# Attention's weighted sums: one burst of 32 matmul records for each set of eight tiles, in place of four bursts of eight

### What does this kernel compute?

```python
q = split_heads(x @ Wq + bq); k = split_heads(x @ Wk + bk); v = split_heads(x @ Wv + bv)
scores = jnp.einsum('bhqd,bhkd->bhqk', q, k) / np.float32(np.sqrt(HD))
scores = jnp.where(adj[:, None, :, :] > 0, scores, jnp.float32(NEG))
attn = jax.nn.softmax(scores, axis=-1)
out = jnp.einsum('bhqk,bhkd->bhqd', attn, v)
out = out.transpose(0, 2, 1, 3).reshape(b, n, D_OUT)
return out @ Wo + bo
```

### What was edited?

The weighted sums of a set are issued in one iteration, 8p + 14 (8p + 12 for the last set): all four key blocks one after another, behind one group of waits, with the same matmuls on the same data. The reciprocal sums' transposes of iteration 8p + 14 still stand ahead of them. A set has 16 matmuls in the source and 32 in the trace, before and after.

```diff
     for p in range(SETS):
-        if 0 <= (k := i - SET_TILES * p - (13 if p < SETS - 1 else 12)) < NB:
-            return p, k
+        if i - SET_TILES * p == (14 if p < SETS - 1 else 12):
+            return p, tuple(range(NB))
     return None
...
                         if outputs_at(i):
-                            p, k = outputs_at(i)
+                            p, ks = outputs_at(i)
                             s, g, b, _ = tile_of(SET_TILES * p)
-                            if k == 0:
...
+                            for signal_pT, by_vector in ((act_pT, False), (dve_pT, True)):
...
+                            pe.wait_ge(*dve_v.at(it, (s, 1), 1 - s))
...
+                                pe.wait_ge(*dve_attn.at(it, p - 1))
-                            for j in range(GH):
-                                h = g * GH + j
-                                last = pe.matmul(OUT_T[j * HD:(j + 1) * HD, b * P:(b + 2) * P],
-                                                 VN[s][:, k, h * HD:(h + 1) * HD], PT[:, p % 2, j, k, :],
-                                                 start=k == 0, stop=k == NB - 1)
-                            if k == NB - 1:
-                                last.then_inc(*pe_av.step(p))
+                            for k in ks:
+                                for j in range(GH):
+                                    h = g * GH + j
+                                    last = pe.matmul(OUT_T[j * HD:(j + 1) * HD, b * P:(b + 2) * P],
+                                                     VN[s][:, k, h * HD:(h + 1) * HD], PT[:, p % 2, j, k, :],
+                                                     start=k == 0, stop=k == NB - 1)
+                            last.then_inc(*pe_av.step(p))
```

More of the change, by code:

```diff
@@ L966, in _ @@
-                            for j in range(GH):
-                                h = g * GH + j
-                                last = pe.matmul(OUT_T[j * HD:(j + 1) * HD, b * P:(b + 2) * P],
-                                                 VN[s][:, k, h * HD:(h + 1) * HD], PT[:, p % 2, j, k, :],
-                                                 start=k == 0, stop=k == NB - 1)
-                            if k == NB - 1:
-                                last.then_inc(*pe_av.step(p))
+                            for signal_pT, by_vector in ((act_pT, False), (dve_pT, True)):
+                                pe.wait_ge(*signal_pT.at(it, max(
+                                    t for t in range(SET_TILES * p, SET_TILES * (p + 1))
+                                    if (t % SET_TILES in BY_VECTOR) == by_vector)))
@@ new lines, in _ @@
+                            pe.wait_ge(*dve_v.at(it, (s, 1), 1 - s))
+                            if p == 0:
+                                if it > 1:
+                                    pe.wait_ge(*dve_pre.at(it, (1, NB - 1), 1))
+                            else:
+                                pe.wait_ge(*dve_attn.at(it, p - 1))
[5 more added lines that the diff above has]
+                                                     start=k == 0, stop=k == NB - 1)
```

### What did one profiled run look like?

How to read it: one execution, slowest core, us unless ns; L and a number is a source line. 1 busy time by engine, 2 the same in 40 slices (tenths; PEclk the granted TensorE clock), 3 DMA queues, 4 the chain that set the end, 5 groups by cost and what they waited for, 6 DMA issues and landing times.

```text
span 496.6 us, 8377 instructions; the slowest of 8 cores (489.0 to 496.6 us)
## 1 busy us (share of the span) xinstructions
PE 454.8 (92%) x2978; PEld 358.8 (72%) x2978; DVE 358.6 (72%) x841; ACT 305.4 (61%) x625; POOL 115.3 (23%) x105
## 2 busy tenths in 40 slices
PE   7889999898999989999997799999899999999990
PEld 6666665566789767989886466666588877889870
DVE  5798888775588655587867988887756764667876
ACT  3459899974655227447574798998554443645642
POOL 1003001003652190120335500000339451002201
PEclk9799999999999999999998999999999999999996
DMA  7589789989200200005288185920600000000002
GB/s 184 181 209 253 204 254 209 230 248 290 98 1 1 65 0 1 0 2 191 66 224 253 53 238 146 236 105 1 221 14 1 0 0 1 1 1 1 1 0 84
DMA packets 29800, 52.98 MB, mean 107 GB/s; under 512 B 2032, under 2 KB 12400, under 8 KB 29680
## 3 DMA queue, kind: packets, MB, share of 16 engines
q1 hardware_dynamic: 29760, 52.45, 37.6%
HBM read 41.96 MB, written 14.68 MB: 114 GB/s over the span
## 4 chain that ended last, share of the span: by engine, by line
PE 70%; DVE 13%; ACT 5%; issue 5%; POOL 4%; DMA 2%; SPq 0%; POOLq 0%; DVEq 0%; ACTq 0%
PE bank L785 12%; PE bank L936 10%; PE bank L762 8%; PE bank L925 7%; PE bank L968 7%; PE bank L741 5%; PE bank L685 4%; PE bank L726 3%; PE bank L744 2%; PE bank L711 2%; PE bank L843 2%; PE bank L857 2%; DMA pT<-in_x_turned 2%; DVE stats L1349 2%; DVE masked L1547 2%
## 5 line engine op out<-in xcount | busy, mean ns | idle before, releaser
L1191 ACT ACTIVATE probs<-masked,nmax 128x512 f32<-128x512 f32 x128 | 91.6, 717 | 23.6 <-DVE nmax L1547 23.5
L1547 DVE CUSTOM_DVE_ANT_0 masked<-bank,mask 128x512 f32<-128x512 f32 x128 | 85.7, 686 | 28.2 <-PE bank L925 26.5
L936 PE MATMUL bank<-ident,probs 128*128 128x128 f32 x512 | 78.0, 275 | 7.3 <-ACT probs L1191 3.3
L936 PEld LDWEIGHTS bank<-ident,probs 128*128 128x128 f32 x512 | 59.8, 140 | 27.1 <-issue 14.3
L1426 DVE TENSOR_TENSOR hid_lo<-hid_z_cat,hid_hi 128x512 fp32r<-128x512 f32 x48 | 38.7, 808 | 41.4 <-ACT hid_z_cat L1098 31.1
L925 PE MATMUL bank<-stk 128*128 128x512 f32 x128 | 60.9, 478 | 4.6 <-issue 3.0
L1183 ACT ACTIVATE pT<-bank 128x512 f32<-128x512 f32 x80 | 46.7, 584 | 6.1 <-PE bank L936 4.6
L1090 ACT ACTIVATE hid_hi<-hid_z_cat,vectors 128x512 fp32r<-128x512 f32 x32 | 23.1, 723 | 32.4 <-PE bank L785 31.7
L925 PEld LDWEIGHTS bank<-stk 128*128 128x128 f32 x128 | 24.1, 189 | 26.1 <-issue 13.1
L968 PE MATMUL bank<-pT,vn 128*32 128x256 f32 x512 | 40.1, 390 | 2.7 <-DVE ag L1589 2.7
L762 PE MATMUL bank<-stk,v_hi 128*128 128x512 f32 x128 | 41.4, 404 | 0.0
(11 more groups left out here) (175 smaller groups left out, 1074.5 us busy)
## 6 DMA issues: line engine op xcount, KB each, us to landing
stk<-qk_parts SPq DMA_DIRECT2D x56, 256.0 KB, 6.2
qk_parts<-adjT_raw SPq DMA_DIRECT2D x8, 512.0 KB, 5.4
adjT_raw<-in_adj_turned SPq DMA_DIRECT2D x4, 1024.0 KB, 9.9
v_lo<-whole_V SPq DMA_DIRECT2D x4, 1024.0 KB, 10.6
qk_parts<-pT SPq DMA_DIRECT2D x6, 512.0 KB, 6.0
probs<-in_adj SPq DMA_DIRECT2D x2, 1024.0 KB, 12.0
pT<-in_adj SPq DMA_DIRECT2D x2, 1024.0 KB, 13.5
res<-in_x SPq DMA_DIRECT2D x4, 512.0 KB, 11.0
```

The source lines that it names most:

```text
L936: last = pe.transpose(bank[:, k * P:(k + 1) * P], PR[:, t % PROBS, k * P:(k + 1) * P], ident[:, :])
L1191: act.activation(PR[:, i % PROBS, :], SM[:, i % MASKED, :], ACT.Exp, scale=-1.0, bias=NMAX[:, i % MASKED:i % MASKED + 1], accum_out=RS[:, ...
L1547: dve.tensor_tensor_reduce(SM[:, i % MASKED, :], banks[4 + i % SCORE_BANKS][:, :], MASK[s][:, b, :], -float(HD) ** -0.5, 3.0e38, ALU.add, ...
```

### How fast was the old version?

| what | value |
|---|---|
| median of 3 runs | 500.05 us (498.67 to 500.71) |
| the profiled execution's own time, and its span | 498.45 us, 496.6 us |
| spans of the 8 cores | 489.0 to 496.6 us |
| busy: TensorE, weight loads, VectorE, ScalarE | 92%, 72%, 72%, 61% of the span |
| exponential of one tile, ScalarE (line 1191) | 717 ns, 128 times |
| copy of one transposed tile, ScalarE (line 1183) | 584 ns, 80 times |
| mask and maximum of one tile, VectorE (line 1547) | 686 ns, 128 times |
| matmul records of the weighted sums (line 968) | 512, 390 ns of one on average |
| one output projection in the chain that ended last (line 726) | 1.93 us for 8 records |
| granted TensorE clock, 276 to 345 us | 1.00 |

### What happened to the run time?

New time over old: 1.0105, so slower.

With the one burst the kernel takes 505.26 us (504.06 to 506.87) against 500.38 before: a ratio of 1.0105, 95% interval 1.0074 to 1.0136. It became slower by about 5 us, where no change was forecast. The profiled execution has a span of 502.2 us (before 496.6). In some executions the cores of one die show a lower granted clock and the kernel takes longer; ratios and averages over cores leave these out and the medians of the experiments do not, so a ratio is not the quotient of its two medians.

A forecast was written before the change was run, and what follows sets the result against it. TensorE and ScalarE were both taken to come near setting the pace, with the chain through TensorE. Terms of +1.6, -2, +1.2 and -0.8 us summed to 0, so 500 us was predicted, range 494.5 to 506.

The forecast's parts named there:

- the sum: Whole kernel: plain sets +1.6 us, Q and K sets -2, output projection spans +1.2, stream ends -0.8, together 0.
- ScalarE running dry: Behind each burst: next exponential about 4.0 us later, ScalarE holding about 3.3 us of work, so starved 0.7 us a set.
- the starvation is eaten by the idle time there was before: Plain sets: 0.7 us starvation eats today's 0.65 us idle; eight sets lose about 0.2 us each, +1.6.
- The relief of TensorE: Attention streams: one burst entry and exit, not four; 0.9 us less TensorE work a set, some 15 us over 16 sets.
- The gain in the sets with Q and K projections: Four sets with Q and K projections, where ScalarE has real slack: 0.5 us gained each, -2 in all.
- The output projections: Two spans with output projections, now next to a burst: 0.6 us lost each, +1.2 in all.
- the stream ends: The two ends of the attention streams: 0.4 us gained each, -0.8 in all.

### Why was the prediction wrong?

The forecast was 500 us, no change, with 494.5 to 506 as range. The kernel takes 505.26 against 500.38 us, ratio 1.0105 (1.0074 to 1.0136).

**Two causes of like size made it slower: the streams themselves lost 3.7 us, where the sum had 0, and half-clock stretches, which were not in the sum at all, took about 3 us of a core.** Averaged over the eight cores and all executions, the span of a core grew from 493.1 to 500.0 us, by 6.9 us; the slowest core, which is the metric, grew less. Of the 6.9 us the two streams account for 3.7, measured where no fall lies. The other 3.2 us are laid to the falls as what is left; 14 more falls on eight cores, at the 1.35 us that one costs in a tail, would be 2.4 us. Each cause was also taken away by itself. With the burst put behind the next score tile the falls stayed as many (mean granted clock 0.977), the second stream with its tail went from 94.80 to 92.06 us where no fall lies (92.95 before the change), and the kernel's ratio from 1.0105 to 1.0027 (average core 494.1 us). With 16 transposes that nothing reads put into each tail, nearly all falls went, the streams stayed slow, and the ratio was 1.0012 (average core 495.6 us).

**The half-clock stretches.** With the last two sets' sums in single bursts, TensorE is busy only 0.83 us of the 3.40 us ahead of 114.9 us in the first stream's tail on core 0 (2.05 of 3.40 us in the same place before), and its granted clock then falls from 1.00 to 0.50, from 2.4 to 1.2 GHz, for 3.4 us. In the profiled execution this happened in ten of the 16 tails (none before) and made such a tail 1.35 us longer; six more falls came near 180 us. The 16 transposes of the identity in that stretch gave the ratio of 1.0012 (0.9987 to 1.0038), with no fall in any tail and the streams' own times unchanged. With the last two sets of a stream in four bursts again, no tail had a fall either, and the ratio was 1.0051 (1.0021 to 1.0081). The filled kernel has fewer falls than the kernel before (one against four in the profiled executions, mean granted clock 0.985 against 0.982), so its 1.0012 is more than the undoing of this cause. The Trainium skill, "TensorE: Matmul & The Clock Gate", section "A second HAM failure mode: psum-queue depth-cycling", tells of a kernel whose TensorE idles between groups of matmuls and whose clock swings between the same two levels; the trace of core 0 agrees, with 0.50 behind the stretch of 0.83 us and 1.00 where it was 2.05 or, filled, 2.73, but core 1 kept 1.00 behind a stretch of 0.83 us of 3.40 as well. Only the 1.35 us of a tail is a clean price. The falls near 180 us cannot be laid to the tail: with two bursts a set no tail has a fall, and all eight cores have one there.

**ScalarE running dry: the mechanism held, the size did not.** The prediction said that the 2.0 us burst holds back the next scores and starves ScalarE 0.7 us a set, about the 0.65 us it idled before. The burst is as long as forecast: 2.03 us lie between the end of the last weight load ahead of it and the load for the next scores (0.17 us idle, then 1.86). But from the end of one exponential to the start of the one behind the burst it takes 4.26 us (4.0 forecast), and ScalarE has 3.17 us of work for it (3.3 forecast), so it idles 1.09 us, in a set in which it had idled 0.53 us in all. The step that failed is that the starvation is eaten by the idle time there was before, but for 0.2 us a set. A plain set went from 9.16 to 9.52 or 9.57 us, 0.36 to 0.41 more where 0.2 was forecast: eight sets, 3.1 us and not 1.6. Moving the burst behind the next score tile cut the idle stretch to 0.34 us and the set to 9.06 us. Two bursts of half the length brought 9.25.

**The relief of TensorE: right, and worth little where it was to count.** A set saves three entries and three exits of a burst; the records' busy time fell from 40.1 to 32.1 us, and a set's chain pieces from 4 x (0.57 + 0.20) = 3.1 to 1.86 + 0.20 = 2.1 us. The Trainium skill, "TensorEngine Tiling (Array Packing)", section "Key Properties", says that changing the tiling mode drains TensorE; the trace agrees, with weight loads idle 0.17 us on the way in and 0.41 us on the way out, now once a set.

**The gain in the sets with Q and K projections did not come.** Forecast 0.5 us each; measured 11.70 to 11.61 us. The step that failed was that TensorE's relief counts where ScalarE has real slack. The bank of the reciprocal sums is freed by a ScalarE copy that stands behind the very exponential that the burst delays, and TensorE needs that bank for the projections. With the copy alone moved ahead of that exponential, nothing waits for it and the set takes 11.15 us.

**The output projections and the stream ends came out on the other sides.** The span with the projections was to lose 0.6 us and gained 0.46 (12.51 to 12.05). The end of a stream was to gain 0.4 and lost: from the sums' transposes of iteration 62 to the neighbour sums it takes 11.16 in place of 9.93 us, since three more key blocks, 1.86 - 0.57 = 1.29 us, stand ahead of the last score tile. The stretch from a stream's first scores to the first transposed sums gained 0.39 us, a term the sum did not have. No run took these spans apart. Both streams together lost 3.7 us on cores with an undisturbed clock, where 0 was forecast.

The average core's 6.9 us are more than the 4.9 us between the medians. The metric is the slowest of eight cores, and which core that is, and which falls it had, differs from run to run: in the profiled executions the spans before were 489.0 to 496.6 us, with the filled tail 493.1 to 496.9, so there the fastest core lost time and the slowest hardly any.

What stays open is why the falls in the unchanged middle of the kernel (171 to 180 us) come on one of eight cores before, on six after, on one with the filled tail, and on eight with two bursts a set; after the change they are the same six cores whose clock fell in the first tail. They follow a stretch in which TensorE waits for VectorE in all of them. Two of the eight cores of the kernel after also passed both tails with no fall, one of them behind the same 0.83 us of 3.40; what set them apart was not tested. The Trainium skill, "TensorE: Matmul & The Clock Gate", section "What's actually happening", says that one kernel shows different numbers of slow matmuls from run to run; no run here shows by itself what decides that.

### What carries over to other kernels?

When an engine in program order feeds two others, price a merged burst by its whole length against the tiles that the consumers hold in hand, not by the overhead that it saves: here 1 us less TensorE work a set cost 0.4 us of pace, putting one more producing step ahead of the burst gave all of that back, and halving it most. Look at what the moved work used to fill: in the thin stretches at the end of a stage it had helped to keep the clock up. And compare all cores, with their granted clock, before a difference is explained by the schedule.

### What did the runs show of the hardware?

- A stretch of TensorE need not be idle for its clock to fall behind it: on core 0, 0.83 us busy of 3.40 us was followed by 3.4 us at 0.50, in which 32 matmul records took 3.59 us and not 1.93; on core 1 the same 0.83 us was not. Filling the stretch with transposes of no use made the kernel faster than it was without them (ratio to the kernel before 1.0012, without them 1.0105).
- Within a burst of 32-column groups the next pass of four starts after 0.22 us (trace: eight passes in 1.86 us with the exit), so one key block costs 0.43 us inside a burst; alone, with the way in and out, it costs 0.57 + 0.20 us.
